# A decoder layer in float32: the input statistics of the next batch move to the end of the pass in front

## The edit

`input_stats` leaves step 0 of the pass. Its call for the following batch stands at the end of step 7, and one call for batch 0's pass stands ahead of the loop. `input_normalised` stays in step 0. (As the passes count, the pass b takes the inputs of batch b + 1.)

```diff
+            def next_input_stats(b):
+                input_stats(b + 1)
+
-            steps = {0: [input_stats, v_part(V1, 1, 1), input_normalised], 1: [v_part(V1, 3, 1), residual_sum, x2_of],
+            steps = {0: [v_part(V1, 1, 1), input_normalised], 1: [v_part(V1, 3, 1), residual_sum, x2_of],
                      2: [part(0), part(1), part(2)], 3: [best_two, part(3), part(4)], 4: [list_places, part(5), part(6)],
-                     5: [part(7), part(8)], 6: [part(9), v_part(V0, 1, 0), part(10), spread_mask], 7: [part(11), v_part(V0, 3, 0)]}
+                     5: [part(7), part(8)], 6: [part(9), v_part(V0, 1, 0), part(10), spread_mask], 7: [part(11), v_part(V0, 3, 0), next_input_stats]}
...
             dve.wait_ge(weights_split, N_WEIGHTS + 1)
+            input_stats(0)
             probabilities_of(0, 0)
             with dve.Fori(0, B - 1) as b:
                 one_pass(b, steps, True)
```

## What the kernel has to compute

```python
def layer_norm(x, g, b):
    mu = jnp.mean(x, axis=-1, keepdims=True)
    var = jnp.mean((x - mu) ** 2, axis=-1, keepdims=True)
    return (x - mu) * jax.lax.rsqrt(var + EPS) * g + b
heads, dim_head = (16, 64)
...
xn = layer_norm(x, g1, b1)
ln_lat = layer_norm(latents, g2, b2)
q = ln_lat @ Wq
kv = jnp.concatenate([xn, ln_lat], axis=1) @ Wkv
...
weight = jnp.einsum('bhld,bhnd->bhln', q * scale, k * scale)
...
weight = jax.nn.softmax(weight.astype(jnp.float32), axis=-1).astype(q.dtype)
out = jnp.einsum('bhln,bhnd->bhld', weight, v)
out = out.transpose(0, 2, 1, 3).reshape(b, l, heads * dim_head)
return out @ Wout
```

## Where the time went without the edit

| | |
|---|---|
| median of 3 runs | 2529.88 us (2528.86 to 2531.02) |
| profiled execution | 2529.97 us, span 2528.2 us |
| TensorE busy | 2289.9 us, 91% |
| VectorE busy | 1860.8 us, 74% |
| ScalarE busy | 1712.1 us, 68% |
| GpSimd busy | 1063.2 us, 42% |
| cross-attention, 600 to 1945 us of the span (1345.00 us) | TensorE busy 1300.59 us, VectorE 934.62 us, ScalarE 912.79 us, granted clock 0.99 |
| one pass of it, from a copy at 1211.89 to the same one at 1294.65 | 82.76 us |
| input statistics on VectorE (16 batches) | from 593.8 to 1800 us of the span |

### One profiled run, no edit

The page is one execution under the profiler, slowest core; times in us unless marked ns, Lnnn a source line. Parts: engine busy times, 40 slices in busy tenths (PEclk is TensorE's granted clock), DMA queues, the critical chain, the costliest instruction groups (busy, mean ns, idle before and its releaser), DMA issues. The chain is left out here.

```text
span 2528.2 us, 62593 instructions
## 1 busy us (share of the span) xinstructions
PE 2289.9 (91%) x18072; PEld 1962.0 (78%) x18072; DVE 1860.8 (74%) x5340; ACT 1712.1 (68%) x4375; POOL 1063.2 (42%) x1098
## 2 busy tenths in 40 slices
PE   6899999995999999999999999999996399999990
PEld 5787787774777877788778877887785399999990
DVE  6888888884776677667766776667764387878866
ACT  5788888883766676667666766676664376766752
POOL 4454555536333443344344434343332234444424
PEclk9999999997999999999999999999998699999995
DMA  7565555551000000000000000000000477777766
GB/s 200 136 137 132 128 132 133 130 125 39 18 18 9 9 17 18 17 2 17 18 18 1 17 17 18 9 9 17 18 9 5 150 236 232 235 243 226 240 207 208
DMA packets 161045, 224.40 MB, mean 89 GB/s; under 512 B 33920, under 2 KB 127744, under 8 KB 160640
## 3 DMA queue, kind: packets, MB, share of 16 engines
q1 hardware_dynamic: 151008, 202.42, 28.8%
q0 software_dynamic: 9664, 20.53, 2.4%
q10 hardware_dynamic: 224, 0.00, 0.0%
HBM read 140.15 MB, written 24.01 MB: 65 GB/s over the span
## 5 line engine op out<-in xcount | busy, mean ns | idle before, releaser
L1350 POOL TENSOR_TENSOR x_ox_lo<-x_ox,x_ox_hi 128x256 fp32r<-128x256 f32 x129 | 127.3, 987 | 518.4 <-ACT x_ox_hi L1461 518.4
L1453 ACT COPY x_pt<-x_work 128x512 f32<-128x512 f32 x512 | 263.0, 603 | 93.8 <-PE x_work L1925 93.7
L501 ACT ACTIVATE prob<-prob,low 128x128 f32<-128x128 f32 (+1 forms) x512 | 229.2, 451 | 55.5 <-DVE low L728 55.4
L1941 PE MATMUL x_av<-x_pt,x_vx 128*64 128x256 f32 x2064 | 252.8, 387 | 1.9 <-ACT x_pt L1453 1.9
L1447 ACT ACTIVATE wox<-wox,x_low 128x512 f32<-128x512 f32 x256 | 182.2, 713 | 72.1 <-DVE x_low L1651 72.1
L1343 POOL TENSOR_TENSOR x_k_lo<-x_whole,x_k_hi 128x512 fp32r<-128x512 f32 x128 | 164.3, 1284 | 140.7 <-ACT x_k_hi L1494 135.0
L1631 DVE COPY x_whole<-x_proj 128x512 f32<-128x512 f32 x192 | 132.5, 690 | 119.2 <-PE x_proj L1840 118.0
L1941 PEld LDWEIGHTS x_av<-x_pt,x_vx 128*64 128x64 f32 x2064 | 138.2, 137 | 104.0 <-issue 49.3
L2310 ACT ACTIVATE h_t<-h_bank,b_s 128x256 f32<-128x256 f32 x312 | 131.0, 471 | 105.7 <-PE h_bank L2502 96.7
L2502 PE MATMUL h_bank<-xg_hi,w_hi 128*128 128x256 f32 x624 | 177.8, 285 | 23.7 <-DVE xg_lo L2375 22.3
L2261 POOL DMA_INDIRECT expert_rows<-y_s,tokens x78 | 99.0, 1269 | 233.5 <-DVE y_s L2410 215.5
(11 more groups left out here) (310 smaller groups left out, 8151.4 us busy)
## 6 DMA issues: line engine op xcount, KB each, us to landing
w_s<-w SPq DMA_DIRECT2D x156, 512.0 KB, 4.8
k_parts<-k_hi SPq DMA_DIRECT2D x128, 128.0 KB, 2.4
q_parts<-q_hi SPq DMA_DIRECT2D x128, 128.0 KB, 2.4
k_parts<-pos_parts SPq DMA_DIRECT2D x128, 64.0 KB, 2.4
k_parts<-k_lo SPq DMA_DIRECT2D x64, 128.0 KB, 2.4
q_parts<-q_lo SPq DMA_DIRECT2D x64, 128.0 KB, 2.4
w_s<-expert_rows SPq DMA_DIRECT2D x16, 512.0 KB, 4.9
b_s<-b SPq DMA_DIRECT2D x39, 128.0 KB, 2.9
```

The lines of the kernel that those rows point to most:

```text
L501: ins = nc.scalar.activation(s, s, ACT.Exp, bias=low[:, u, c:c + 1], scale=-1.0, accum_out=den[:, u, c:c + 1])
L1350: pool.tensor_tensor(ox_lo[:, m % 2, :], ox[:, m % 2, :], ox_hi[:, m % 2, :].bitcast(F32), ALU.subtract).then_inc(ox_ready.sem, 1)
L1453: nc.scalar.copy(pt[:, PT_AT + u % QUAD, :], work[u % QUAD][:, :]).then_inc(pt_taken.sem, 1)
L1941: ins = matmul(av[DH_X * o:DH_X * (o + 1), 0:S], vx[:, n, DH_X * h:DH_X * (h + 1)], pt[:, u:u + 3:2, n * P:(n + 1) * P], start=(n == 0), s ...
```

## Forecast, written ahead of the run

TensorE was taken to set the cross-attention's pace, busy 1300.59 of 1345.00 us. A delay of 2.2 to 2.7 us less 1.4 a pass, 12 to 20 us in 15 passes, plus one or two ahead of the loop, gave 2546 us (2533 to 2560).

## On the chip

Slower: a run takes 1.8% more time than it did.

The kernel became slower: 2573.6 us (2573.3 to 2577.75, 4 runs) against 2529.37 us (2528.71 to 2531.02, 4 runs), a ratio of 1.0178 with the 95% interval 1.016 to 1.0195. The forecast had the side right and less than half of the size: 2546 us, range 2533 to 2560.

A forecast was written before the change was run, and what follows sets the result against it.

The forecast's parts named there:

- the side: Whole kernel: predicted slower, chance 0.83, against faster 0.08 and within 0.2% 0.09.
- The statistics are not hidden behind the copy and hold back the jump: VectorE's loop end: 2.17 us of statistics stand behind the copy that waits 3.44 us, and the jump comes after them.
- After the jump the next instruction is as late as before, 2.96 us, so the scores start 2.2 to 2.7 us later: VectorE behind the jump: masked scores that began at 1215.53 us then begin at 1217.7 to 1218.2.
- TensorE falls behind by 2.2 to 2.7 us a pass: TensorE's transposes need banks the scores free; already waiting 0.66 us for x_low, they have no slack: 2.2 to 2.7 us.
- 1.4 us a pass come back from TensorE's waits for x_x and x_x_t: Cross-attention: TensorE's waits of 10.3 and 9.5 us, 14 times each, vanish, giving back 1.4 us a pass.
- VectorE's chain to them would be only 0.5 us later: VectorE, steps 0 to 2: having lost the statistics, the chain behind x_x and x_x_t is only about 0.5 us later.
- The forecast net of 0.8 to 1.3 us a pass: Cross-attention: TensorE's delay less what its vanished waits give back, 12 to 20 us in 15 passes.

## Looking back

### Why the prediction was right in its side and wrong in its size

The main cause has two parts, each tested alone, and together they made the change cost 44.2 us (2573.6 against 2529.37 us). The first is the order of the work: the statistics behind the last copy cost 29.4 us when the loop's code stays where it was (2556.62 against 2527.24 us). To keep it there, eleven semaphore increments ahead of the loop were made by SyncE instead of VectorE. Some 12 of these 29.4 us go with seven passes in which TensorE's clock fell. The second is the place of the loop's code on VectorE, which the extra call of the statistics ahead of the loop pushed down by eleven instructions. It makes up the rest, some 15 us (44.2 less 29.4; 17.0 us between the two medians, 2573.6 and 2556.62, which come from different comparisons). The same shift alone, made in the kernel before by eleven increments that nothing waits for, costs 23.5 us (2550.74 us).

- The statistics are not hidden behind the copy and hold back the jump: right. They start as the copy ends, and the jump follows them, 2.7 us behind the start of the copy where it was 0.1 us before. Put ahead of that copy, whose wait hides them, they take 33.6 us off the changed kernel (2540.0 us).
- After the jump the next instruction is as late as before, 2.96 us, so the scores start 2.2 to 2.7 us later: this step failed. The gap grew to 5.14 us and the first score came 4.29 us later against the copy (7.93 instead of 3.64 us behind its start). The gap is not one delay but two, the jump's own of 2.7 to 3.0 us and a second one at a fixed place in the code. Before, that place was 14 instructions behind the jump, with two of the four scores ahead of it; after, it is 3 behind, ahead of all four, and the second gap there is 2.1 us. With the code put back, the gap ahead of the first score was 3.23 us with the order unchanged.
- TensorE falls behind by 2.2 to 2.7 us a pass: right for the order alone, too small for the change. TensorE's wait for x_low, which says that VectorE has taken the scores, went from 5.1 us in 14 loop ends to 52.4, 3.4 us more at each. With the code put back it was 38.9 us, 2.4 more at each.
- 1.4 us a pass come back from TensorE's waits for x_x and x_x_t, the normalised inputs: right in size. They were 19.8 us before and are gone. The reason given, that VectorE's chain to them would be only 0.5 us later, had the same size wrong: the last normalisation (x_zctx) begins 15.52 us behind the copy instead of 12.78, 2.7 us later. TensorE was later still, 12.49 instead of 8.10 us behind the copy when it left the transposes.
- The clock: the sum had no term for it, and this was missed. In the changed kernel the granted clock falls once a pass (0.57 over 3.4 us behind a wait of 3.66 us). There the 16 transposes take 3.36 us, against 2.31 in one piece at full clock in the kernel before with its code moved down. 14 times the 1.05 us make 14.7 us, an estimate; the busy time of TensorE grew by 15.4 us. In the kernel with the code put back two neighbouring passes with the same waits took 84.80 us with the fall and 83.42 without; 14 falls at that price would make 19 us. Both estimates are part of the two costs above, not a third beside them.

With the code put back, the passes at full clock took 83.38 us on average, against 82.45, the mean of 13 passes from jump to jump before: 0.9 us more. The forecast net of 0.8 to 1.3 us a pass was thus the price of the order at full clock. The measured mean in the changed kernel is 85.45 us, 3.0 us more.

That the second gap is code loading is supported by the queue's own records; no run changes the loading alone. In the changed kernel between 1318 and 1328 us (each mark a fortieth of the stretch):

```profile
DMA  0000000000000000100000000000000000010000
GB/s 0 0 0 0 0 0 0 0 0 0 0 0 0 0 0 0 33 0 0 0 0 0 0 0 0 0 33 0 0 0 0 0 0 0 0 33 0 0 0 0
...
q14 instruction: 3, 0.02, 0.8%
```

Three packets of the instruction queue come after the jump, near 1322.1, 1324.5 and 1326.9 us, and the first score begins at 1326.39 only, behind the second. The branch is at 1321.12, so the packets start 1.0, 3.4 and 5.8 us behind it. In the kernel before, the first two start 1.3 and 3.7 us behind the branch at 1211.97, much the same: the packets did not come later, the code that needs the second one stands nearer to the loop's start. The Trainium skill's page "Runtime: NRT & Kernel Launch", section "Instruction fetch mechanics", says that a taken branch out of the loaded window forces a DMA fetch of the target before execution goes on. The traces agree: 2.7 to 3.0 us pass behind VectorE's jumps in all six kernels, and a packet of the instruction queue lies in that time at each loop end looked at. On the clock, the page "TensorE: Matmul & The Clock Gate" of the Trainium skill, section "Part 1: The HAM clock gate", says that the array's clock is gated to 1.2 GHz when it has been idle. The row with 0.57 behind the wait of 3.66 us agrees. In the kernel with the code put back the clock also fell, in 7 of 13 passes, behind waits of no more than 1.8 us.

### What to carry to other kernels

Read a loop end by where the work stands: work behind the last copy that waits held back the jump by its whole length here, and the same work ahead of that copy was hidden in the wait (2573.6 against 2540.0 us). A gap with the reason "issue" behind a jump is no constant: adding eleven instructions ahead of a loop cost 23.5 us over its 14 jumps, so an edit of an engine's program ahead of its loop needs a control with the loop's code held in its place. A wait of TensorE costs more than its length where the clock falls behind it, by 1.38 us in the two passes compared here; look at the granted clock of the stretch after the wait.

### What was not expected of the hardware

- Eleven increments of a semaphore, which nothing waits for, slowed a kernel of 2527 us by 0.9% by moving a loop's code: the gap behind VectorE's jump went from 2.7 to 4.8 us on average (2.96 and 4.66 us in the loop ends shown).
- The place of the code mattered most where the statistics were hidden (32.6 us) and least where they were exposed (15 to 17 us). How much of this difference comes from the clock, which fell in both kernels that have them exposed, is not separated.
- The granted clock fell in some passes and not in others of one kernel, with the same waits ahead (1.74 and 1.08 us; 1.72 and 1.07 us). What decides between them the runs do not show.
